# Stack rows of one load moved from adjacent partitions to every second partition, in an attention and butterfly-FFN kernel

## The chip, the cores and the metric

The kernel runs on one core of a Trainium2 chip. The metric is the device time of one execution in microseconds; the lower the better. Times of before are the median of three executions.

## The reference

The input `x` is 32 batches of 128 tokens with 256 features. One cross-attention and one feed-forward block are added to it, each after a layer norm:

```
x = x + xattn(layernorm(x), ctx, ctx, Wq, Wk, Wv, Wo, query_pos, key_pos, mask)
x = x + ffn(layernorm(x), W_exp, b_exp, up, up_bias, down, W_con, b_con, down_bias)

xattn: 16 heads of 16;  scores = Q K^T / 4 - slope[h] * (query_pos - key_pos), masked
       e = exp(scores - max);  attn = e / (1 + sum e);  out = (attn V) Wo^T
ffn:   h = x W_exp + b_exp;  h = butterfly(h, up);  h = gelu(h + up_bias)
       h = butterfly(h, down);  y = h W_con + b_con + down_bias
```

## The kernel before

The 32 batches are worked on in 8 groups of 4. The attention is a software pipeline of 11 steps (`FIRST_STEP` is -2, `LAST_STEP` is 8). In each step four groups are in flight: one takes the maxima of its scores (`maxima`), the one before it is attended (`attend`), the one after next gets its query projection (`project`), the next one its key and value projections (`value`). Every engine runs a program of its own over the same steps, and semaphores hold them together. From step 2 on the steps also carry pieces of work that turn the butterfly weights into two dense matrices: "down mixes" in steps 2 to 5, "up blocks" in step 6, "up mixes" in step 7, "products" in step 8. After the pipeline comes a second program block, the feed-forward part with those dense matrices, over 8 groups.

Scores are computed in bfloat16 with three-part splits. A query or key value is split into a high, a middle and a low part (L717, L861, L726, L617), the parts are stored to a scratch tensor in DRAM (`part_scr`, L486), and loaded back in another order as "stacks": `q_stack` and `k_stack` have 96 partitions of parts (six blocks of 16 rows, in which the three parts of a query meet the three parts of a key), then 6 rows of positions and ones, and 3 rows of maxima. TensorE contracts over 102 or 105 of these partitions (`score_half`, L1031), so the order of the 96 part rows does not matter as long as both stacks have the same one.

The SP engine issues all transfers, in one order. `load_stacks` (L489) issues, for each half of the heads, four DMAs per side: three that bring part rows (48, 32 and 16 rows of 8 KB, L508) and one that brings the 3 position rows (L511). The tuple of each piece is (first block of the stack, first block of the scratch, number of blocks):

```
for side, st, pieces in ((0, q_stack[r], [(0, 0, 3), (3, 0, 2), (5, 0, 1)]),
                         (1, k_stack[r], [(0, 0, 3), (3, 1, 2), (5, 2, 1)])):
```

`STACK_DMAS` is 8, and TensorE waits ahead of the maxima's scores for all eight of a half (`stack_in`, L1177), at score i = 0 for the first half and at i = 4 for the second. In a step the SP issues, in this order: the last maxima of `attend`, the next `x`, the parts of `value`, then the two halves of the stacks of `value` with moves of maxima between them (`move_max`, L520), masks (L551), the next context (L478), and the parts of `project` (L486). Three loads for the butterflies come between: `w_con` into `down_x` at the end of step 1 (L572), `up_factors` (L531) and `w_exp_t` (L535) in step 6, and `down_factors` (L575) at its end. ScalarE's first mix (`mix_start`, L741, activation at L751) waits for `w_con`.

Stacks of even groups lie in `attend_mem`, those of odd groups in `odd_stack_mem`. Steps -2 to 0 run with masks (L1026); after step 0 TensorE reads a register and takes one of two branches for the rest of the pipeline (L1239 to L1244).

Of the kernel before, what the change touches and what calls it, by code (L numbers as in the profile page):

```python
# [48 lines left out]
HEADS, HD = 16, 16  # L49
# [28 lines left out]
def build(nc, x, ctx_t, masks, pos, slopes, w_attn, w_exp_t, w_con, up_bias, out_bias,  # L78
# [4 lines left out]
    with ExitStack() as stack:  # L83
# [225 lines left out]
        def wait_apart(eng, s, value):  # L309

            if isinstance(value, int):
                wait(eng, s, value)
            else:
                eng.wait_ge(s, value)
                eng.sem_inc(waits_passed, 1)
# [137 lines left out]
        def use(s, name, g):  # L454

            return at(slot_table[s], name, g)
# [13 lines left out]
        with nc.Block() as block:  # L470
            @block.sync
            def _(sp):
# [16 lines left out]
                def load_stacks(g, attend, half):  # L489

                    r = g.start % 2
                    if half == 0:
                        if g.start == 0:
                            sp.wait_ge(pos_stored, 32)
                        if g.start == 1:
                            sp.wait_ge(w_split, 4)
                            load_ones(1)
                    for side in range(2):
                        wait_apart(sp, parts_stored[2 * side + half], 16 * (g.n + 1))
                    if attend is not None:  # L500

                        wait_apart(sp, bank_full[0][1], use(0, "exp", attend) + GB * (half + 1))
                    for side, st, pieces in ((0, q_stack[r], [(0, 0, 3), (3, 0, 2), (5, 0, 1)]),
                                             (1, k_stack[r], [(0, 0, 3), (3, 1, 2), (5, 2, 1)])):
                        scr = part_scr[r, side, half].rearrange("a (i h) n -> (a i) (h n)", h=HH)
                        to = st[:, half].rearrange("p h n -> p (h n)")
                        for row, first, n in pieces:
                            sp.dma_start(to[HD * row:HD * (row + n)], scr[HD * first:HD * (first + n)])\  # L508
                                .then_inc(stack_in[r][half], 16)
                        row = 6 * HD + (PARTS if side == 0 else 0)  # L510
                        sp.dma_start(to[row:row + PARTS],  # L511
                                     pos_scr[side, :, bass.ds(g.n, 1), half * HH:(half + 1) * HH].rearrange("a g h n -> a (g h n)"))\
                            .then_inc(stack_in[r][half], 16)
# [9 lines left out]
                def step(butterfly, maxima, attend, project, value):  # L523
# [16 lines left out]
                    if value:  # L540
                        load_stacks(value, attend, 0)
                    if maxima:
                        move_max(maxima, 1)
                    if value:
                        load_stacks(value, attend, 1)
# [31 lines left out]
                def load_ones(r):  # L577

                    for t, a, b in ((q_stack[r], 6 * HD, 6 * HD + PARTS), (k_stack[r], 6 * HD + PARTS, SCORE_ROWS_M)):
                        sp.dma_start(t[a:b].rearrange("p f h n -> p (f h n)"), ones[0:b - a, :]).then_inc(ones_in[r], 16)  # L580
# [853 lines left out]
```

## Time and profile before

| what | us |
|---|---|
| median of 3 runs | 532.82 (531.75 to 532.99) |
| the profiled execution | 533.5 |
| its span, first to last instruction | 531.7 |
| PE busy in the span | 460.1 (87%) |
| DVE, ACT, POOL busy | 321.5, 290.3, 179.7 |
| mean granted TensorE clock | 0.95 |

The span is taken from the profiled execution. The attention pipeline takes its first 340 us, the feed-forward part the rest. Names in the rows are those of memory regions, in which several tensors live at different times: `attend_mem` and `odd_stack_mem` are the stacks here, `project_mem` the projections, their parts, and the butterfly factors, and `down_x` the down matrix.

### The profile page before, as it was taken

The page shows a single profiled execution, that of the slowest core. Times are in us where ns is not written, and L with a number is a line of the kernel's source. Part 1 is how long each engine was busy: PE and PEld are TensorE (multiplying, and loading weights), DVE is VectorE, ACT ScalarE, POOL GpSimd, SP SyncE. Part 2 cuts the span into 40 slices and gives each one's busy share as a digit, 9 for nine tenths or more (in the row PEclk, how much of TensorE's full clock was granted, in tenths as well). Part 3 has the DMA queues.
Part 4 walks back from the last instruction along what each step waited for, and adds up shares of the span by engine and source line. Part 5 has one row for each costly group of instructions (what it writes and reads, how often), then busy time and mean ns, then how long its engine had stood idle before and what let it go on. Part 6 is the DMA issues. An engine that isn't in the chain of part 4 may idle for free. (4 is left out here: it accounts for less than half of the span.)

```text
span 531.7 us, 11116 instructions
## 1 busy us (share of the span) xinstructions
PE 460.1 (87%) x4202; PEld 387.1 (73%) x4202; DVE 321.5 (60%) x655; ACT 290.3 (55%) x534; POOL 179.7 (34%) x314
## 2 busy tenths in 40 slices
PE   0854849966999999999888689799999999999996
PEld 0633637855877878787665476689999899999985
DVE  5974937664688797867648654445444535544442
ACT  2551336625777686776448546446544554655351
POOL 4331524226657585773306600112030303203010
PEclk9976978996999999999998879999999999999999
DMA  8979997992897979799792000001010110101011
GB/s 294 288 199 195 286 186 237 197 258 107 176 233 204 198 234 191 210 190 254 214 194 58 4 1 2 0 2 39 0 39 0 39 39 0 39 0 39 1 39 41
DMA packets 30943, 65.56 MB, mean 123 GB/s; under 512 B 5186, under 2 KB 22338, under 8 KB 27458
## 3 DMA queue, kind: packets, MB, share of 16 engines
q1 hardware_dynamic: 30900, 64.97, 48.4%
q8 instruction: 29, 0.48, 0.4%
q14 instruction: 14, 0.11, 0.1%
HBM read 47.00 MB, written 17.56 MB: 121 GB/s over the span
## 5 line engine op out<-in xcount | busy, mean ns | idle before, releaser
L836 DVE TENSOR_REDUCE neg_max<-psum 128x4 f32<-128x512 f32 x128 | 81.9, 682 | 39.3 <-PE psum L1031 38.4
L1343 PEld LDWEIGHTS psum<-attend_mem,attend_mem 128*128 128x128 f32 x768 | 98.0, 191 | 3.3
L1343 PE MATMUL psum<-attend_mem,attend_mem 128*128 128x256 f32 x768 | 100.2, 283 | 0.0
L1297 DVE TENSOR_TENSOR attend_mem<-odd_stack_mem,attend_mem 128x512 fp32r<-128x512 f32 x64 | 48.4, 756 | 83.2 <-ACT attend_mem L1283 83.2
L1331 PE MATMUL psum<-project_mem,value_mem 128*128 128x512 f32 x384 | 96.2, 392 | 1.4 <-PEq L470 1.4
L1282 ACT ACTIVATE odd_stack_mem<-psum,hid_bias 128x512 f32<-128x512 f32 x64 | 44.2, 690 | 86.7 <-PE psum L1331 85.2
L1331 PEld LDWEIGHTS psum<-project_mem,value_mem 128*128 128x128 f32 x384 | 69.1, 189 | 13.7 <-issue 1.6
L686 ACT ACTIVATE exps_mem<-psum 128x512 f32<-128x512 f32 x128 | 68.8, 591 | 16.9 <-PE psum L1031 16.9
L1263 POOL TENSOR_TENSOR odd_stack_mem<-x_all,bias_sum 128x1024 f32<-128x1024 f32 x8 | 19.2, 2399 | 153.3 <-DMA out_x<-odd_stack_mem 134.4
L1031 PE MATMUL psum<-odd_stack_mem,odd_stack_mem 102*128 102x128 bf16 (+1 forms) x512 | 44.1, 229 | 12.4 <-ACT exps_mem L686 9.1
L1031 PE MATMUL psum<-attend_mem,attend_mem 102*128 102x128 bf16 (+1 forms) x512 | 45.4, 229 | 10.3 <-issue 7.1
L617 POOL TENSOR_TENSOR project_mem<-project_mem,project_mem 128x512 bf16<-128x512 f32 x32 | 37.5, 1183 | 37.6 <-ACT project_mem L726 37.6
L1031 PEld LDWEIGHTS psum<-attend_mem,attend_mem 102*128 102x128 bf16 (+1 forms) x512 | 33.3, 102 | 21.5 <-issue 14.3
L1031 PEld LDWEIGHTS psum<-odd_stack_mem,odd_stack_mem 102*128 102x128 bf16 (+1 forms) x512 | 32.8, 102 | 20.3 <-issue 16.1
L1283 ACT ACTIVATE attend_mem<-psum,hid_bias 128x512 fp32r<-128x512 f32 x64 | 43.7, 682 | 0.0
L643 POOL TENSOR_SCALAR down_x<-down_x,mixw 128x256 f32<-128x256 f32 x24 | 22.1, 932 | 30.4 <-ACT down_tmp L751 30.4
L1090 PE MATMUL psum<-project_mem,project_mem 128*128 128x512 f32 x96 | 28.5, 454 | 4.1 <-DVE project_mem L966 4.1
L694 ACT ACTIVATE heads_t<-psum 128x512 f32<-128x512 f32 x32 | 19.1, 598 | 22.0 <-PE psum L1046 22.0
L717 ACT ACTIVATE project_mem<-psum 128x512 bf16<-128x512 f32 x32 | 18.7, 594 | 21.9 <-PE psum L1090 21.9
L1090 PE MATMUL psum<-value_mem,project_mem 128*128 128x512 f32 x96 | 28.6, 439 | 0.0
L726 ACT ACTIVATE project_mem<-project_mem 128x512 bf16<-128x512 f32 x32 | 19.9, 630 | 15.9 <-DVE project_mem L861 15.9
L1090 PE MATMUL psum<-w_oh,exps_mem 128*128 128x256 f32 x128 | 25.1, 297 | 3.8 <-DVE exps_mem L972 2.3
(105 smaller groups left out, 748.3 us busy)
## 6 DMA issues: line engine op xcount, KB each, us to landing
part_scr<-project_mem SPq DMA_DIRECT2D x32, 384.0 KB, 6.5
attend_mem<-part_scr SPq DMA_DIRECT2D x16, 384.0 KB
odd_stack_mem<-part_scr SPq DMA_DIRECT2D x16, 384.0 KB
x_all<-in_x SPq DMA_DIRECT2D x8, 512.0 KB, 7.7
project_mem<-in_ctx_t SPq DMA_DIRECT2D x8, 512.0 KB, 9.7
value_mem<-in_masks SPq DMA_DIRECT2D x8, 512.0 KB, 9.1
attend_mem<-part_scr SPq DMA_DIRECT2D x16, 256.0 KB
odd_stack_mem<-part_scr SPq DMA_DIRECT2D x16, 256.0 KB
```

The source lines that it names most:

```text
L617: nc.gpsimd.tensor_tensor(part(n, 2), rest[:, n % 2], part(n, 1), ALU.subtract)\
L643: nc.gpsimd.tensor_scalar(ends[o], ends[1], second[o], None, ALU.mult).then_inc(mix_scaled, 1)
L686: nc.scalar.activation(exps[i % 2][:, 4 * q:4 * q + 4, :].rearrange("p h n -> p (h n)"), SLOT[0][:, q, :], ACT.Exp).then_inc(bank_free[0][ ...
L726: nc.scalar.activation(part(n, 1), rest[:, n % 2], ACT.Copy).then_inc(part2_done, 1)
L836: nc.vector.tensor_reduce(neg_max[:, n, b, 4 * q:4 * q + 4], SLOT[slot][:, q, :].rearrange("p (h n) -> p h n", n=P), AX_X, ALU.max, negate ...
L1031: last = nc.tensor.matmul(dst[:, j * P:(j + 1) * P], keep[0:rows, s, h, tok], move[0:rows, s, h, tok], start=(not with_masks and j == 0), ...
L1090: last = nc.tensor.matmul(dst, l, r_, start=(first_in_bank and i == 0), stop=(i == len(terms) - 1), skip_group_check=True)
L1282: nc.scalar.activation(gf[:, buf], HB[buf], ACT.Gelu, bias=hid_bias[:, c:c + 1])
L1283: nc.scalar.activation(gh[:, buf], HB[buf], ACT.Gelu, bias=hid_bias[:, c:c + 1])\
L1297: nc.vector.tensor_tensor(gl[:, buf], gf[:, buf], gh[:, buf].bitcast(F32), ALU.subtract)\
L1331: last = nc.tensor.matmul(HB[c % HID_BUFS], w[:, k, cols], t[:, k, :], start=(n == 0), stop=(n == 5))
L1343: last = nc.tensor.matmul(Y[b // 2][:, (b % 2) * DM:(b % 2 + 1) * DM], t[:, c % HID_BUFS, tok], w[:, c, :], start=(c == 0 and i == 0 and b ...
```

## The change

The part rows of one load no longer go to adjacent partitions. The 48 rows go to partitions 0, 2, ..., 94; the 32 rows to 33, 35, ..., 95; the 16 rows to 1, 3, ..., 31. Together they fill partitions 0 to 95 as before, and both stacks have the same order. Number, size, source and order of the DMAs stay as they are.

```
                         for row, first, n in pieces:
-                            sp.dma_start(to[HD * row:HD * (row + n)], scr[HD * first:HD * (first + n)])\
+                            at_row = {0: 0, 3: 2 * HD + 1, 5: 1}[row]
+                            sp.dma_start(to[at_row:at_row + 2 * HD * n - 1:2], scr[HD * first:HD * (first + n)])\
                                 .then_inc(stack_in[r][half], 16)
```

## Rows read from the trace of the kernel before

**Rows 1.** The page, 40 equal slices of 13.3 us, in tenths

```profile
PE   0854849966999999999888689799999999999996
...
DMA  8979997992897979799792000001010110101011
```

**Rows 2.** Windows of steps 3 to 5: busy per engine, clock, DMA share, GB/s

```profile
150.48:180.80 30.32, 29.19 (x365) 23.91 (x364) 24.26 (x53) 21.98 (x47) 20.62 (x39) 1.00 0.91 215
...
211.00:241.40 30.40, 29.48 (x368) 24.19 (x366) 24.89 (x53) 22.34 (x47) 20.62 (x39) 1.00 0.88 200
```

**Rows 3.** Timeline of PE: start, us, instruction, idle before and releaser

```profile
47.23 0.59 PE L1026 MATMUL psum<-mask_add,ident_bf 128*128 128x512 bf16 x1 [3.88 <-DMA attend_mem<-pos_scr]
...
56.45 0.39 PE L1026 MATMUL psum<-mask_add,ident_bf 128*128 128x512 bf16 x1 [0.29 <-DMA attend_mem<-pos_scr]
...
77.02 1.01 PE L1031 MATMUL psum<-attend_mem,attend_mem 105*128 105x128 bf16 x8 [7.12 <-issue]
...
83.14 1.64 PE L1090 MATMUL psum<-value_mem,project_mem 128*128 128x512 f32 x6
...
109.12 0.62 PE L1031 MATMUL psum<-odd_stack_mem,odd_stack_mem 105*128 105x128 bf16 x8
...
113.29 1.63 PE L1090 MATMUL psum<-value_mem,project_mem 128*128 128x512 f32 x6
...
124.41 1.01 PE L1031 MATMUL psum<-odd_stack_mem,odd_stack_mem 105*128 105x128 bf16 x8 [8.91 <-ACT exps_mem L686]
...
130.83 0.62 PE L1031 MATMUL psum<-odd_stack_mem,odd_stack_mem 105*128 105x128 bf16 x8
...
156.81 0.62 PE L1031 MATMUL psum<-attend_mem,attend_mem 105*128 105x128 bf16 x8
...
161.25 0.62 PE L1031 MATMUL psum<-attend_mem,attend_mem 105*128 105x128 bf16 x8
```

**Rows 4.** Windows, columns as in rows 2, stretches with and without stack loads

```profile
36.00:55.00 19.00, 11.52 (x52) 7.92 (x50) 11.39 (x17) 3.55 (x7) 3.07 (x7) 0.66 1.01 196
...
96.00:115.00 19.00, 18.62 (x180) 15.90 (x182) 13.93 (x26) 10.71 (x22) 4.55 (x8) 1.00 1.02 190
116.00:121.00 5.00, 0.00 (x0) 0.00 (x0) 0.00 (x0) 0.00 (x0) 0.00 (x0) 0.95 1.05 413
```

**Rows 5.** The page: DMA queues; DMA issues with KB each, us to landing

```profile
q8 instruction: 29, 0.48, 0.4%
...
attend_mem<-part_scr SPq DMA_DIRECT2D x16, 384.0 KB
...
project_mem<-in_w_exp_t SPq DMA_DIRECT2D x1, 1028.0 KB, 7.7
...
down_x<-in_w_con SPq DMA_DIRECT2D x1, 1024.0 KB, 10.7
```

**Rows 6.** Timelines of DVE, ACT and PE: what stands beside the waits

```profile
70.77 1.27 DVE L861 SCALAR_TENSOR_TENSOR project_mem<-psum,project_mem 128x512 f32<-128x512 f32 x2
...
122.88 0.91 ACT L751 ACTIVATE down_tmp<-down_x,mixw 128x256 f32<-128x256 f32 x2 [9.61 <-DMA down_x<-in_w_con]
...
253.75 0.20 DVE L881 TENSOR_TENSOR project_mem<-project_mem 128x32 f32<-128x32 f32 x1 [1.22 <-DMA project_mem<-in_up_factors]
...
255.19 0.40 PE L1031 MATMUL psum<-attend_mem,attend_mem 102*128 102x128 bf16 x4 [0.80 <-DVE neg_max L836]
```

**Rows 7.** Timeline of SP's queue: start and us of the issues

```profile
62.78 1.25 SPq L508 DMA_DIRECT2D odd_stack_mem<-part_scr  x3
...
112.13 1.56 SPq L572 DMA_DIRECT2D down_x<-in_w_con  x1
```

**Rows 8.** Windows, columns as in rows 2, after PE's two longest waits

```profile
77.00:83.00 6.00, 5.98 (x36) 4.84 (x37) 1.95 (x4) 2.27 (x6) 0.00 (x0) 0.51 1.01 210
...
124.00:130.00 6.00, 5.59 (x56) 4.60 (x60) 3.46 (x10) 4.83 (x10) 5.41 (x11) 0.50 0.01 3
```

## The prediction

> **What bounds the kernel now.** I read the 40 slices of the page first [rows 1]. PE is full in the feed-forward part (from 340 us on) and nearly full in the middle of the attention; its low digits stand in the first 150 us. The DMA digits are high over the same first 290 us and near nothing after. So a change of the stack loads can only act in the attention, and only where PE waits for what a DMA brings, directly or through another engine.
>
> The windows of the three middle steps come next [rows 2]: each lasts 30.2 to 30.4 us, with PE busy for 29.2 to 29.5 of them at full clock. There the loads, though the DMA share is 0.9, are hidden behind PE, and PE sets the pace. Then the timeline of PE in the early steps, read for the idle times ahead of an instruction [rows 3]. Three places stand out:
>
> - A, step 0: PE waits 3.88 us at 47.23 for the position rows, the last DMA of the first stack half, and 0.29 us at 56.45 for the second half.
> - B, step 1: PE stands idle for 7.12 us and starts at 77.02. The row says "issue": the profile shows no releaser.
> - C, step 2: PE waits 8.91 us until 124.41 for ScalarE's exponentials. ScalarE had itself waited 9.61 us, for the load of `w_con` [rows 6], because the mix that needs it stands ahead of the next exponentials in its program.
>
> The last view is the windows by what was on the DMA queues [rows 4]. While stacks are loaded the 16 DMA engines are fully busy (share 1.01 and 1.02) but move only 196 and 190 GB/s. Right after, from 116 to 121 us, the same engines, as busy, move 413 GB/s; what drains there are loads to and stores from all 128 partitions, `w_con` among them, whose rows are 8 KB as the stack rows are. The stack loads therefore run at half rate, and not for their row size. What is left as the difference is where their rows land.
>
> **The change, part by part.** No instruction and no DMA is added or removed; the 48, 32 and 16 rows of a load go to other partitions. SP's issues should cost as before (1.25 us for three [rows 7]). TensorE reads the same contiguous partitions. So the whole effect is the rate of 96 loads.
>
> One group's stacks are four times 384, 256, 128 and 24 KB, 3.24 MB. At 192 GB/s that is 16.9 us. Bounds for after: no better rate (16.9 us), and the 413 GB/s of a load to all partitions (7.9 us). I take about 300 GB/s, 11 us, since the 48 and the 32 rows now span 95 and 63 partitions, but the 16 rows only 31, and the position rows still go to three neighbours. That is a choice between the bounds, nearer to the upper rate.
>
> The Trainium skill's "SBUF — State Buffer" (Door 1: The DMA port swizzle) says that partitions 0 to 63 share eight of the sixteen ports on the DMA side, 64 to 127 the other eight, and that partitions 32 apart share one, at about 27 GB/s each. By it, as an estimate, the fullest port of a side's three loads gets 8, 4 and 4 rows of 8 KB now and 4, 2 and 2 afterwards: 4.8 and 2.4 us, a group in 19 and 9.6 us. The trace's half rate is near the first number; by the second the sum below would be some 20 us instead of 16.8.
>
> Now the three places, each in terms of the trace of before:
>
> A: the first half's transfers have landed at 47.2; at twice the rate or nearly, they would have by 43.3, when PE falls idle. Both waits go: 4.2 us (bounds 3.5 and 4.2). No other input of step 0 is late.
>
> B: here the stacks of group 1 are issued from 62.78 on [rows 7]; A's first half landed 12 us after its first issue, which from 62.78 gives 74.8, more with the maxima's moves between: close to 77.0. So I take B for a stack wait although the row doesn't say so. The next thing that PE needs is the bank that DVE empties until 72.04 [rows 6]. If everything else is in time, 77.02 - 72.04 = 5.0 us go; if B isn't the stacks' doing, none. Between the two stands the branch ahead of step 1, whose code must be fetched, through the same DMA engines (the instruction queue has 29 packets [rows 5]). I take 3.3 us.
>
> The clock: after B the granted clock is 0.51 for six microseconds [rows 8], the level of 1.2 GHz, where PE had stood still for 7 us before. The same run of work takes 83.14 - 77.02 = 6.1 us there and 113.29 - 109.12 = 4.2 us at full clock one step on [rows 3]: 1.9 us. With a wait of 3 to 4 us left it is open whether the clock falls; I count 1.0 of the 1.9.
>
> C: `w_con` is issued at 112.13 [rows 7] and lands 10.7 us later [rows 5], at 122.8, since until about 115 the queues are still draining stacks that were issued from 94 us on [rows 4]. Were those gone by 107, only the masks, the context and the parts would be ahead of it, most of them already moved. The 1028 KB of `w_exp_t` land in 7.7 us with half a megabyte of other traffic around it [rows 5]; 1 MB at 413 GB/s alone is 2.5 us. I take 5.2 us to landing, which brings ScalarE's start from 122.88 to 117.3: 5.5 us (bounds: 3.0 with 7.7 us to landing, 8.9 when the wait goes wholly). The clock, at 0.50 after the wait [rows 8], costs here 130.83 - 124.41 = 6.4 us against 161.25 - 156.81 = 4.4 us: 2.0 us, and I count all of it, as a wait under 4 us is left (bounds 0 and 2.0).
>
> D, step 6: DVE waits 1.22 us for `up_factors`, which come behind stacks, and PE waits 0.80 us for DVE right after [rows 6]. I count 0.8 us (bounds 0 and 1.0).
>
> In steps 3 to 5 and in the feed-forward part I cost the edit at nothing: PE's own work of 29.2 to 29.5 us a step hides the loads [rows 2]. Once the loads are shorter no transfer waits longer for its turn; the stall left in C is that of `w_con` itself.
>
> Sum: 4.2 + 3.3 + 1.0 + 5.5 + 2.0 + 0.8 = 16.8 us, from 3.5 + 0 + 0 + 3.0 + 0 + 0 = 6.5 to 4.2 + 5.0 + 1.9 + 8.9 + 2.0 + 1.0 = 23.0. The span of 531.7 becomes 514.9. The profiled execution took 533.5, 0.7 above the median of 532.8, so I take the sum from the median: 516.0.
>
> **The rivals.** *B is not the stacks' doing* (the forecast without its 4.3 us). For it: the row names no releaser, the first matmuls after the gap belong to the attended group, whose stacks landed long ago, and the branch is just there. Against it: the landing worked out above. Then 16.8 - 4.3 = 12.5 us: 520.3.
>
> *All stalls go.* The loads reach 400 GB/s, B was the stacks' doing wholly, and no clock is lost: up to 23 us, 510 us.
>
> *The rate stays.* The half rate could come from the number of rows in one load (48, 32, 16 instead of 128) and not from where they land; nothing in the trace has few rows over all partitions. Then nothing moves: 532.8. The Trainium skill speaks for it: "SBUF — State Buffer" (Can I just issue two DMAs to hit both halves?) says that only one transfer that spans all 128 partitions reaches all ports. By that the loads would stay as they are; no row here tells.
>
> *Slower.* The three loads of a side now lie interleaved instead of side by side. While one drains, the next starts on the engines that are free; before, it went to other partitions, now to the neighbours of the same ones. If this made the overlapping loads collide so that a group takes 19 us instead of 16.9, A's two waits grow by some 2 us, and `w_con` lands 2 us later: 4 us in sum, 536.8. It decides only if the collisions cost more than the spread of each load gives, that is from a rate under 192 GB/s on. I see no row for it; the share is already 1.01.
>
> **How the numbers follow.** The forecast gets 0.50, B without gain 0.24, all stalls gone 0.13, the rate stays 0.08, slower 0.05. The predicted time is that of the first, 516.0. Its own range is 512 to 519.5. The range reaches to the neighbours: 509 (all stalls gone) to 525 (B without gain and C at its lower bound, 533 - 8); what is left out is the two last cases and a little of the third, some 0.15 to 0.2. A difference of 0.3%, 1.6 us, is about what a measurement of this kernel can tell from no change. Faster by more than that: 0.87; within it: 0.08; slower: 0.05.
>
> **What would show it.** The windows while stacks are loaded should read about 300 GB/s instead of 190 to 196, at the same bytes, and the slow stretch should be 11 us long instead of 19. PE's wait for the position rows in step 0 should be gone; the idle time ahead of step 1 should be under 4 us; ScalarE's wait for `w_con` should be 3 to 5 us, and the clock after it 1.00. Steps 3 to 5 should last 30.3 us as before, and the feed-forward part 191 us. The prediction is wrong if the rate stays under 220 GB/s (then all of it falls), or if a wait of the same length stands at the same places with another releaser.

## The result, and the profile after

The changed kernel takes 525.32 us (median of 4, 525.01 to 525.79) against 532.41 us of the kernel before (4 runs, 531.75 to 532.99): ratio 0.9859, 95% interval 0.9833 to 0.9886. It is 7.1 us faster; 16.8 were forecast, and 525.32 lies just outside the range of 509 to 525. The spans of the two profiled executions are 531.7 and 523.3 us, 8.4 apart; the ledger below is made in spans.

The page of the kernel after, the lines that answer to [rows 1] and [rows 5]:

```profile
span 523.3 us, 11116 instructions
...
PE   0856879959999999999888678899999999999996
...
DMA  8969896973958769487930000001010010101011
...
down_x<-in_w_con SPq DMA_DIRECT2D x1, 1024.0 KB, 7.4
```

Its timeline of PE, the places that answer to [rows 3]:

```profile
45.01 0.59 PE L1027 MATMUL psum<-mask_add,ident_bf 128*128 128x512 bf16 x1 [1.68 <-DMA attend_mem<-pos_scr]
...
71.92 1.01 PE L1032 MATMUL psum<-attend_mem,attend_mem 105*128 105x128 bf16 x8 [3.91 <-issue]
...
78.20 1.63 PE L1091 MATMUL psum<-value_mem,project_mem 128*128 128x512 f32 x6
...
104.16 0.62 PE L1032 MATMUL psum<-odd_stack_mem,odd_stack_mem 105*128 105x128 bf16 x8
...
116.12 1.01 PE L1032 MATMUL psum<-odd_stack_mem,odd_stack_mem 105*128 105x128 bf16 x8 [5.58 <-ACT exps_mem L687]
...
122.59 0.62 PE L1032 MATMUL psum<-odd_stack_mem,odd_stack_mem 105*128 105x128 bf16 x8
...
142.18 0.63 PE L1032 MATMUL psum<-attend_mem,attend_mem 105*128 105x128 bf16 x8
```

All three waits are shorter, and none is gone: 3.88 to 1.68, 7.12 to 3.91, 8.91 to 5.58 us. ScalarE's wait for `w_con`, the cause of the third, went from 9.61 [rows 6] to 6.28 us:

```profile
114.59 0.91 ACT L752 ACTIVATE down_tmp<-down_x,mixw 128x256 f32<-128x256 f32 x2 [6.28 <-DMA down_x<-in_w_con]
```

Setting the same instruction of PE in both traces side by side gives the ledger:

| PE reaches | before | after | ahead by |
|---|---|---|---|
| step 0, first scores | 47.23 | 45.01 | 2.2 |
| step 1 | 77.02 | 71.92 | 5.1 |
| step 2 | 109.12 | 104.16 | 5.0 |
| step 2, behind the wait for ScalarE | 124.41 | 116.12 | 8.3 |
| step 3 | 150.48 | 142.18 | 8.3 |
| step 6 | 241.41 | 232.82 | 8.6 |
| step 7 | 276.36 | 267.15 | 9.2 |
| step 8 | 309.01 | 299.49 | 9.5 |
| feed-forward part | 340.37 | 331.95 | 8.4 |

Windows of the kernel after, with the columns of [rows 2]: the stacks of step 0, step 1 behind the wait, a stretch of 128-partition transfers, step 2 behind the wait, step 3, and a stack stretch of a middle step:

```profile
37.00:52.00 15.00, 9.10 (x39) 6.19 (x39) 9.42 (x13) 3.02 (x5) 2.35 (x3) 0.65 1.00 247
...
71.92:77.92 6.00, 6.00 (x36) 4.85 (x37) 1.95 (x4) 2.28 (x6) 0.63 (x1) 0.50 1.01 244
...
108.00:113.00 5.00, 2.54 (x32) 1.73 (x29) 2.55 (x5) 0.31 (x1) 0.00 (x0) 1.00 1.05 409
116.00:122.00 6.00, 5.88 (x60) 4.88 (x64) 3.70 (x11) 4.54 (x9) 5.33 (x12) 0.50 0.01 3
142.18:172.50 30.32, 29.41 (x370) 24.21 (x368) 24.81 (x54) 22.23 (x47) 20.64 (x39) 1.00 0.75 214
...
160.00:175.00 15.00, 14.58 (x138) 12.97 (x138) 11.12 (x21) 9.96 (x20) 9.49 (x19) 1.00 0.95 226
```

Three things are to be seen. The stack loads move 247 GB/s where they moved 196 [rows 4], while the transfers to all partitions still move 409. The clock is at 0.50 behind both waits, as before [rows 8]. And a middle step still lasts 30.3 us, though its DMA share fell from 0.91 [rows 2] to 0.75: there the gain in rate is worth nothing.

SP's timeline of the kernel after shows a cost that the forecast had put at nothing:

```profile
60.85 1.82 SPq L509 DMA_DIRECT2D odd_stack_mem<-part_scr  x3
62.71 0.46 SPq L512 DMA_DIRECT2D odd_stack_mem<-pos_scr  x1
```

Three part loads take 1.82 us to issue instead of 1.25 [rows 7]. The position load behind them takes 0.46 us; its median before was 0.30, and its own pattern is the same.

### The profile page after: what moved, and what is told of

It reads as the page before. It is cut to its first block and busy times, and to the rows that moved or that the text cites. A ratio compares the mean times of both kernels' runs of the same rounds, so it can differ in the third digit from the quotient of the medians.

```text
span 523.3 us, 11116 instructions
## 1 busy us (share of the span) xinstructions
PE 460.7 (88%) x4202; PEld 388.3 (74%) x4202; DVE 322.0 (62%) x655; ACT 289.9 (55%) x534; POOL 179.9 (34%) x314
## 5 line engine op out<-in xcount | busy, mean ns | idle before, releaser
L837 DVE TENSOR_REDUCE neg_max<-psum 128x4 f32<-128x512 f32 x128 | 81.9, 681 | 30.3 <-PE psum L1032 29.2
L1032 PEld LDWEIGHTS psum<-odd_stack_mem,odd_stack_mem 102*128 102x128 bf16 (+1 forms) x512 | 32.4, 102 | 16.6 <-issue 12.0
L1091 PE MATMUL psum<-project_mem,project_mem 128*128 128x512 f32 x96 | 27.4, 441 | 3.2 <-DVE project_mem L967 3.2
L1091 PE MATMUL psum<-w_oh,exps_mem 128*128 128x256 f32 x128 | 26.9, 311 | 3.8 <-DVE exps_mem L973 2.3
```

Of the source, the lines that this page charges most:

```text
L837: nc.vector.tensor_reduce(neg_max[:, n, b, 4 * q:4 * q + 4], SLOT[slot][:, q, :].rearrange("p (h n) -> p h n", n=P), AX_X, ALU.max, negate ...
L1032: last = nc.tensor.matmul(dst[:, j * P:(j + 1) * P], keep[0:rows, s, h, tok], move[0:rows, s, h, tok], start=(not with_masks and j == 0), ...
L1091: last = nc.tensor.matmul(dst, l, r_, start=(first_in_bank and i == 0), stop=(i == len(terms) - 1), skip_group_check=True)
```

## The experiments

Ratios are to the kernel before, run beside each edit on the same chip. Rates are also given divided by the DMA share, as speed while busy: 196 / 1.01 = 194 GB/s for stacks before, 247 for stacks after, 413 / 1.05 = 393 for transfers to all partitions [rows 4].

One thing disturbs every comparison of spans by a microsecond or two: the length of step 8, in which the DMA engines do next to nothing. Here it is in the kernels before and after, in e8 and in e3:

```profile
309.01:340.37 31.36, 25.04 (x291) 19.67 (x290) 18.48 (x42) 17.80 (x31) 1.64 (x3) 0.95 0.01 1
299.49:331.95 32.46, 25.52 (x290) 20.08 (x290) 18.48 (x42) 17.78 (x31) 1.63 (x3) 0.94 0.01 1
302.12:333.51 31.39, 25.07 (x292) 19.68 (x290) 18.50 (x42) 17.80 (x31) 1.64 (x3) 0.95 0.01 1
297.24:330.40 33.16, 26.66 (x290) 20.94 (x290) 18.48 (x42) 17.77 (x31) 1.63 (x3) 0.90 0.01 1
```

It lasts 31.1 us in e5 and f1, 31.4 in the kernel before, e1, e6, e7 and e8, 31.6 in f2, 32.4 or 32.5 in the changed kernel, e2 and f0, and 33.2 in e3, e4 and f3. It goes with the granted clock of the step (0.99 in the shortest, 0.90 in the longest) and not with the layout: e8 has the strided loads and 31.4, e3 the adjacent ones and 33.2. So the place that PE has reached at the start of step 3 is given below beside the spans: 150.48 us before and 142.18 after.

**e1: adjacent rows, other blocks.** 48 rows to partitions 32-79, 32 rows to 0-31, 16 rows to 80-95.

```
                         for row, first, n in pieces:
+                            row = {0: 2, 3: 0, 5: 5}[row]
                             sp.dma_start(to[HD * row:HD * (row + n)], ...
```

> The kernel before, adjacent partitions kept, but the loads of a side go to other blocks: 48 rows to 32-79, 32 rows to 0-31, 16 rows to 80-95. Nothing leaves the computation. Theory P (the rate is set by the fullest group of partitions that share a port): the fullest port gets 4, 4 and 4 rows instead of 8, 4 and 4 before and 4, 2 and 2 after, so the slow stretch reads between the two, some 215 to 230 GB/s, SP's three issues stay at 1.25 us as the pattern is contiguous, and the time lies between before and after, about 528 to 530. Theory S (only the stride between rows matters, or the lower half against the upper as a whole): 190 to 196 GB/s and 532 us.

526.95 us, ratio 0.9896 (0.9847 to 0.9946). Its windows in step 0 and in step 1, and its issues:

```profile
37.00:53.00 16.00, 9.29 (x39) 6.41 (x38) 9.22 (x12) 3.02 (x5) 2.26 (x2) 0.64 1.02 221
98.00:109.00 11.00, 10.62 (x79) 9.25 (x77) 8.24 (x15) 6.46 (x12) 3.57 (x3) 1.00 1.02 222
```

```profile
62.06 1.24 SPq L509 DMA_DIRECT2D odd_stack_mem<-part_scr  x3
63.34 0.30 SPq L512 DMA_DIRECT2D odd_stack_mem<-pos_scr  x1
```

The rate, 221 / 1.02 = 217 GB/s, is between 194 and 247, as theory P wanted it, with no stride at all. The issues cost what they did before, so the extra 0.6 us for three belongs to the stride. PE's three waits are 2.89, 4.44 and 6.54 us. The time was 1 us better than expected and its interval overlaps that of the changed kernel. In the traces PE reaches step 3 at 144.21 us, 2.0 behind the changed kernel; step 8 gives 1.1 of that back.

**e6: every fourth partition.** Three loads of 32 rows a side, rows i, i+4, ... over all 128 partitions.

```
-SCORE_ROWS = 6 * HD + 2 * PARTS
+SCORE_ROWS = 118          # SCORE_ROWS_M = 128
...
-                            sp.dma_start(to[HD * row:HD * (row + n)], scr[HD * first:HD * (first + n)])\
+                            sp.dma_start(to[row::4], scr[HD * first:HD * (first + n)])\
```

> The best spread that I can make of three loads a side: each of 32 rows, to every fourth partition over all 128 (rows i, i+4, ...), positions, ones and maxima on the partitions between; TensorE contracts over 118 and 128 partitions. The loads bring 64 of the 96 rows from the wrong place of the scratch, so the scores are not the reference's; bytes and number of DMAs are the same. SP waits once more for the ones ahead of the first stacks of each kind. 
523.57 us, ratio 0.9785 (0.9728 to 0.9843). Windows in step 0 and in two middle steps:

```profile
37.00:49.00 12.00, 7.95 (x36) 5.44 (x35) 8.40 (x11) 3.02 (x5) 2.27 (x2) 0.68 0.87 289
...
160.00:175.00 15.00, 14.58 (x129) 12.68 (x119) 10.38 (x19) 9.64 (x20) 8.11 (x14) 1.00 0.77 258
...
190.00:205.00 15.00, 14.58 (x131) 12.72 (x123) 10.51 (x21) 9.52 (x20) 8.26 (x15) 1.00 0.80 261
```

While busy the engines move 289 / 0.87 = 332 and 258 / 0.77 = 335 GB/s. So loads of 32 rows are not slow for being small, and theory P holds for the busy rate; 330 were expected of the stretch itself, and that missed with 289. The share in step 0 is well below 1 (0.87): the engines now run out of work. SP needs 10 us for the two halves' issues, which is the likely next limit.

This run also shows what the forecast's rate would have been worth. PE's wait at A is gone, and C's is not shorter than in the changed kernel: ScalarE gets `w_con` 7.9 us after its issue.

```profile
43.45 0.59 PE L1028 MATMUL psum<-mask_add,ident_bf 128*128 128x512 bf16 x1
```

```profile
114.08 0.91 ACT L753 ACTIVATE down_tmp<-down_x,mixw 128x256 f32<-128x256 f32 x2 [6.81 <-DMA down_x<-in_w_con]
```

PE reaches step 3 at 140.73 us, 1.5 ahead of the changed kernel; most of what the spans are further apart (520.9 against 523.3) is step 8. B can't be compared: SP's added wait for the ones puts the stacks of group 1 off by 2.1 us (62.97 against 60.85).

**e8: more issues.** The changed kernel with each position load cut into its three rows.

```
-                        sp.dma_start(to[row:row + PARTS], pos_scr[side, :, ...
+                        for i in range(PARTS):
+                            sp.dma_start(to[row + i:row + i + 1], pos_scr[side, i:i + 1, ...
```

> The changed kernel with each load of three position rows cut into three loads of one row: the same bytes, 12 DMAs a half instead of 8, which costs SP about 1.5 us more of issue time a half. Theory I (SP's issue, which the stride has made slower, limits the rate now): in step 0 the halves land 1.5 and 3 us later than 44.8 and 52.9, and the time rises by 2 us or more, to 527 or 528. Theory P (the issue is hidden behind the transfers): the second half lands at 53 as before, within 0.5 us, and the time stays within 1 us of 525.3.

526.55 us, ratio 0.9841 (0.9799 to 0.9884): by the times not told apart from the changed kernel. Its first scores and a middle stack stretch:

```profile
47.72 0.58 PE L1028 MATMUL psum<-mask_add,ident_bf 128*128 128x512 bf16 x1 [4.24 <-DMA attend_mem<-pos_scr]
```

```profile
160.00:175.00 15.00, 15.00 (x163) 13.20 (x160) 11.01 (x22) 10.12 (x22) 9.60 (x19) 1.00 0.78 213
```

The first half came 2.7 us later in step 0 (47.72 against 45.01), more than either theory said, and in the middle steps the share fell from 0.95 to 0.78 and the rate from 226 to 213 GB/s. While busy they were faster (273 against 238), for a reason that no run isolates; so the edit changes two things. PE reaches step 3 at 144.70 us, 2.5 behind the changed kernel, and step 8 gives 1.1 of it back. So more issues of the same bytes did hold back a half, as theory I has it, though by more than their issue time. It does not say how much of the changed kernel's rate the issues cost.

**e7: small position loads** from group 2 on.

```
+                        hs = HH if g.start < 2 else 1
-                        sp.dma_start(to[row:row + PARTS], ...half * HH:(half + 1) * HH]...
+                        sp.dma_start(to[row:row + PARTS, 0:hs * GT], ...half * HH:half * HH + hs]...
```

> The changed kernel, but from group 2 on the loads of the position rows bring one head of eight (24 KB become 3 KB; the scores of those groups lack their positions). Theory N (the three neighbouring position rows hold up the few DMA engines that carry them, and so the end of each stack half): from step 1's loads on, a half lands 1 us earlier or more, and w_con with it. Rival: under 0.3 us, the bytes only. Time 524 to 525.3.

522.36 us, ratio 0.9763 (0.9714 to 0.9812), more than expected; the wait for ScalarE in step 2 is 5.81 us, no shorter. A stack stretch of a middle step, and step 1 behind PE's wait:

```profile
160.00:175.00 15.00, 14.59 (x130) 12.70 (x119) 10.38 (x19) 9.66 (x21) 8.11 (x15) 1.00 0.89 252
```

```profile
71.67:77.67 6.00, 5.82 (x42) 4.46 (x43) 2.54 (x5) 2.45 (x6) 0.09 (x1) 0.72 1.00 233
```

The rate while busy is 283 GB/s against 238: the three neighbouring rows do hold the engines up. But middle steps hide that. Of the 2.2 us in the spans (521.1 against 523.3) 1.1 are step 8, and part of the rest is the clock in step 1: it is 0.72 in these six microseconds, where it was 0.50 in the changed kernel, behind a wait of 4.45 us, longer than the 3.91 there. Groups 0 and 1 were not edited, so this is not the edit's doing. `w_con` lands 7.7 us after its issue (106.02, 113.71), so it does not come sooner for the faster stacks either.

**e4 and e5: no branch ahead of step 1**, in the changed kernel and in the kernel before.

```
-                with pe.If(any_masked > 0):
-                    pipeline(pe, partial(step, True), 1)
-                with pe.Else():
-                    pipeline(pe, partial(step, False), 1)
+                pipeline(pe, partial(step, False), 1)
```

> The changed kernel without the branch ahead of step 1: TensorE runs the program without masks at once (the masked path is left out; with these inputs no row is masked). Theory F (the rest of the idle time ahead of step 1 is the branch and the fetch of its code): PE starts step 1 at 70.2 instead of 71.9, when DVE has emptied the bank, and the maxima's scores wait until the stack half lands at 72.4; 525.3 - 1 = 524 or so. Theory S (stack wait in another place): PE starts at 71.9 as before. If the clock does not fall, 2 us more are won.

> The kernel before without the branch ahead of step 1 (the masked path is left out; no row is masked here). Theory S (the stack half held PE there as well): PE starts the attended group's scores when DVE has emptied the bank, at about 72, then waits for the stack half until 76.8, and the time moves by 1 us or less: 531.5. Theory F (the fetch of the branch's code alone held PE): PE goes through step 1 from 72 on without a wait, 527 to 528.

e4: 523.96 us, ratio 0.9819 (0.9777 to 0.9861). e5: 533.24 us, ratio 0.9984 (0.9966 to 1.0002), no change. Step 1 on PE, first of e4, then of e5:

```profile
69.51 0.90 PE L1032 MATMUL psum<-attend_mem,attend_mem 105*128 105x128 bf16 x8 [1.68 <-DVE project_mem L862]
...
72.51 1.04 PE L1032 MATMUL psum<-odd_stack_mem,odd_stack_mem 102*128 102x128 bf16 x8 [2.09 <-DMA odd_stack_mem<-pos_scr]
```

```profile
72.27 0.91 PE L1031 MATMUL psum<-attend_mem,attend_mem 105*128 105x128 bf16 x8 [1.68 <-DVE project_mem L861]
...
77.58 1.03 PE L1031 MATMUL psum<-odd_stack_mem,odd_stack_mem 102*128 102x128 bf16 x8 [4.41 <-DMA odd_stack_mem<-pos_scr]
```

Place B had two gates one behind the other that opened at nearly the same time. The branch held the attended group's scores, which need no new stack; with it gone they start when DVE is done. But the maxima's scores behind them then wait for the stack half, until 77.58 before and 72.51 after, within 0.3 us of where they start with the branch in after (72.72) and within the same in before (77.82). So the "issue" row was the branch, and behind it the stacks held PE all the same.

The branch's own length is not fixed, and it may hang on the stack loads too. The instruction queue `q8` brings pieces of 16 KB. Two of them start at 71.7 us in the kernel before and take 2.4 us each; one starts at 68.7 in the changed kernel and takes 1.3. PE starts 2.9 and 2.0 us after they end. That these pieces are the branch's code, and that they wait among the stack loads, fits these numbers, but the trace does not say whose code they are.

**e2 and e3: `w_con` early**, in the changed kernel and in the kernel before.

```
                     if project and project.start + 1 < G:
                         load_x(project.n + 1, (project.start + 1) % 2)
+                    if maxima and maxima.start == 1:
+                        sp.dma_start(down_x[:], w_con).then_inc(wc_in, 16)
...
-                    if maxima and maxima.start == 1:
-                        sp.dma_start(down_x[:], w_con).then_inc(wc_in, 16)
```

> The changed kernel, with w_con issued in step 1 right after the load of x, when the queues are nearly empty, instead of at the end of the step. Theory C (the wait of ScalarE for w_con is all that holds step 2): the 5.6 us of PE idle time go, and the half clock after it (2.0 us): 525.3 - 7.6 = 517.7 us. Rival: the stacks of that step come 2.5 us later behind w_con and something else waits: 521 or more.

> The kernel before with the same early w_con. Theory C: 8.9 us idle and 2.0 us of half clock go: 532.4 - 10.9 = 521.5 us, and the changed layout is then worth only its gains in steps 0 and 1, some 4 to 5 us. Rival: the slow stacks, delayed by w_con, hold PE at a new place, 525 or more.

e2: 517.37 us, ratio 0.9690 (0.9647 to 0.9733). e3: 523.63 us, ratio 0.9798 (0.9724 to 0.9872); its runs scatter from 518.6 to 525.7. The first mix of e2 on ScalarE has no wait any more:

```profile
108.43 0.90 ACT L752 ACTIVATE down_tmp<-down_x,mixw 128x256 f32<-128x256 f32 x2
```

Theory C holds for e2 (7.1 us in the spans, 523.3 to 516.2; 7.7 at step 3, which it reaches at 134.51; 7.6 expected) and for e3 (9.9 us in the spans, 531.7 to 521.8; 11.8 at step 3, reached at 138.67; 10.9 expected). With `w_con` out of the way the layout is worth 138.67 - 134.51 = 4.2 us at step 3 instead of 8.3: about half of its gain was that `w_con` came earlier. In the spans it is 5.6 instead of 8.4, as step 8 was long in e3.

**f0 to f3, run together.** f0 is the changed kernel again. f1 adds to e2 that the position loads go first; f2 is the same with e1's layout; f3 is f1 with the branch ahead of step 0.

```
+                    for side, st in ((0, q_stack[r]), (1, k_stack[r])):      # f1, f2, f3
+                        ...the position load of this side...
                     for side in range(2):
                         wait_apart(sp, parts_stored[2 * side + half], 16 * (g.n + 1))
...
-                step(True, None, *groups(0))                                 # f3
...
-                    pipeline(pe, partial(step, False), 1)                    # f3, and the masked path
+                    pipeline(pe, partial(step, False))
```

> The changed kernel once more, unedited, so that the next three are compared with it on the same chip: ratio to the kernel before 0.986, as it was.

> The changed kernel with w_con issued early, and the two position loads of a half issued ahead of the wait for the stored parts instead of behind each side's part rows. Theory I (part of a half's time is SP's issue, 0.46 us for each position load, which now lies in time that SP waits anyway): the half lands about 0.9 us earlier in step 0 and PE's wait of 1.7 to 2.3 us there falls to about 1; step 1 starts with the branch's fetch and gains nothing more. Ratio to the kernel before 0.967 to 0.968, against 0.969 with w_con early alone. Theory P (ports alone): the position rows go first instead of last and the end of the half does not move by more than 0.3 us.

> The layout of adjacent rows in other blocks (48 rows to 32-79, 32 to 0-31, 16 to 80-95), w_con early, positions first. With w_con out of the way the layout counts in steps 0 and 1 alone, where this one landed its first half 1.4 us later than the changed kernel did (46.2 against 44.8). Theory P: 1.5 to 2 us slower than the previous kernel. Rival: the cheaper issues of the contiguous pattern make up for it, within 0.5 us.

> As f1_positions_first, with the branch over masked rows taken ahead of step 0 instead of step 1, so that step 0 too runs without its mask matmuls. Theory F (code fetch holds PE at the branch for 2 to 4 us): the fetch now falls into the time in which PE waits for the first stacks, PE starts step 0 at 45 to 46.5 and step 1 when DVE has emptied the bank; the 16 mask matmuls of step 0 go too, some 2 us where PE is not held by DVE. 3 to 5 us less than f1: ratio 0.959 to 0.963. Rival: the stacks of group 1 hold PE in step 1 then, and under 2 us are won.

f0: 525.70 us, ratio 0.9874 (0.9836 to 0.9912), the first measurement again. f1: 518.26, ratio 0.9733 (0.9693 to 0.9772). f2: 519.37, ratio 0.9749 (0.9711 to 0.9786), by the times not told apart from f1; in the traces it is 3.0 us behind at step 3 (138.73 against 135.73). None of that is in step 0, where 1.4 were expected (first scores at 46.33 against 46.38, at 204 and 227 GB/s); 2.6 are there when PE starts step 1 (76.34 against 73.74). f3: 523.28, ratio 0.9819 (0.9781 to 0.9857). First scores of step 0, in f1 and in f3:

```profile
46.38 0.59 PE L1028 MATMUL psum<-mask_add,ident_bf 128*128 128x512 bf16 x1 [2.83 <-DMA attend_mem<-part_scr]
```

```profile
53.86 1.01 PE L1033 MATMUL psum<-attend_mem,attend_mem 102*128 102x128 bf16 x8 [10.23 <-issue]
```

f1 took 0.9 us of issues out of the way of the parts and its first wait did not shrink: 2.83 us against 2.30 in e2. That speaks for the transfers as the limit in step 0 and not the issues, though f1 also puts the position rows first, and e8 speaks the other way. f3 was a miss: placed there, the branch costs 10.2 us of PE idle time, and no run took apart what these consist of. A 16 KB piece of `q8` starts 7.2 us after PE fell idle there (50.8 against 43.6), lands at 52.1, and PE starts 1.8 us after that, while the DMA share is 1.01: it looks as if the code had waited for the stacks. e2, without further edits, has the lowest ratio of all: it beats both kernels.

## Why the prediction was wrong

It had the direction right, and that the gain comes from the place of the rows and is made at these three waits. The size was too large, and not for one reason. Of the 8.4 us between forecast and ledger, the rate accounts for 2.0 at A, the landing of `w_con` for 2.2, the two clock terms for 3.0, and step 8 for 1.1.

**The first step that failed: "I take about 300 GB/s, 11 us".** Measured were 247 GB/s in step 0 and 226 in a middle step; 3.24 MB take 13.1 us at 247. Between the bounds of 192 and 413 the choice went too near the upper one, although two facts of the edit spoke for less: the 16 rows span only 31 partitions, and partitions 96 to 127 get no part rows. e6 shows what a spread over everything gives (332 while busy), e1 shows a smaller step (217), e7 that the position rows take their share (283 instead of 238 while busy). But e6, with 289 GB/s in step 0, takes 523.57 us; even without the 2.1 us of its added wait that is over 521, so a right rate alone would not have given 516.

**The second: "I take 5.2 us to landing", since the masks, the context and the parts would be "most of them already moved".** SP's timeline of the kernel after:

```profile
103.12 0.37 SPq L552 DMA_DIRECT2D value_mem<-in_masks  x1
103.60 0.36 SPq L478 DMA_DIRECT2D project_mem<-in_ctx_t  x1
105.68 1.44 SPq L486 DMA_DIRECT2D part_scr<-project_mem  x2
107.16 0.53 SPq L573 DMA_DIRECT2D down_x<-in_w_con  x1
```

They are issued only 4.0 to 1.5 us ahead of `w_con`, as in the kernel before, and A and B move all four forward together. With `w_con` they are 2.88 MB; as an estimate, that takes 7.1 us at the 409 GB/s of 108 to 113 us. 7.4 were measured, and 6.9 in f0, the same kernel. Faster stacks do not help: 7.9 us in e6 and 7.7 in e7.

By terms:

- A, 4.2 us: 2.2 measured, as the first half lands at 45.0 and not by 43.3. This is below the bound of 3.5.
- B, 3.3 us: 3.2 measured. The stacks held PE there, as said, but the branch opened at nearly the same time, which the forecast had as either-or. e5 puts it right: taking the branch away alone gives nothing. That the size came out so near is in part luck, as it was a choice between the bounds.
- C, 5.5 us: 3.3 measured, near the bound of 3.0.
- The clock, 1.0 and 2.0 us: nothing. The same runs of work take 78.20 - 71.92 = 6.3 us and 122.59 - 116.12 = 6.5 us at the level of 1.2 GHz, as before [rows 3]. The second term was counted on "a wait under 4 us is left"; 5.6 were left. The first failed with 3.9 left.
- D, 0.8 us: 0.6 between steps 6 and 7.
- "The feed-forward part and the middle steps: nothing": right for both. But step 8 takes 1.1 us longer after (340.37 - 309.01 = 31.4 against 331.95 - 299.49 = 32.5), with no stack load left in it. As e8, with the same strided loads, has 31.4, this goes with the clock in that step and not with the layout; why the clock falls at other places from one kernel to the next stays open.

In sum 2.2 + 3.2 + 3.3 + 0.6, less 1.1 in step 8, plus 0.2 in small shifts between, is the 8.4 us of the spans; 16.8 were forecast. The two clock terms and their 3 us should have stood in the upper bound alone.

**"SP's issues should cost as before"** was wrong too: 1.82 us for three against 1.25, and the position load behind them 0.46 against 0.30. f1 speaks against a cost in step 0, e8 for one; how large it is stays open. In the middle steps, where moves of maxima stand between the halves, the share falls to 0.95, but those steps hide it.

**The rivals.** "The rate stays" is refuted by e1: with the same loads, rows and bytes, and no stride, the rate goes with their place; and by e6, whose loads of 32 rows are the fastest. Before, in e1 and after, the three loads of a side fill the same 96 partitions in sum, so what counts is how each load by itself is spread. The Trainium skill's "SBUF — State Buffer" (Door 1: The DMA port swizzle) counts 8, 4, 4 rows on the fullest port before, 4, 2, 2 after; by the same count e1 has 4, 4, 4 and e6 2, 2, 2. The order of the rates while busy, 194, 217, 247, 332 GB/s, agrees; the halving of the time from before to after does not: 194 to 247 is a factor of 1.27. Its other rule (Can I just issue two DMAs to hit both halves?), by which only a transfer over all 128 partitions reaches all ports, does not keep loads over partitions 0 to 95 from getting faster. "Slower" did not come: the rate rose. "All stalls go" did not come either: all three waits are still there, and at the faster loads of e6 only A's is gone.

## What to carry to other kernels

When the DMA share is 1 and the rate is half of what other transfers reach in the same trace, look at which partitions the slow ones name: spreading the same rows gave 194 to 247 GB/s while busy here, and 332 over all 128. Then price only the waits that end on those transfers, and take the time to landing from a row with the same traffic around it, or from all bytes that are issued shortly ahead of it, not from its own bytes. A large load that is needed once, as `w_con`, belongs well ahead of its use: in e2 it is issued at 80 us and takes 9.7 us to land, longer than in either kernel, and at 108 nothing waits for it. Moving that one line was worth as much as the whole layout. And before a microsecond of the span is put down to an edit, look at whether the same steps gained it.

## What the runs showed of the hardware that was not expected

- A load whose destination steps by two partitions takes longer to issue, 0.6 us against 0.4, and so does the unchanged load right behind it (0.46 against 0.30). Without the stride (e1) both are as before.
- The wait ahead of a stretch does not price its clock: six microseconds at 0.50 behind 3.91 us of idle time in the changed kernel, and at 0.72 behind 4.45 us in e7.
- A branch of TensorE's program costs an idle time that changes with what surrounds it: 10.2 us ahead of step 0 (f3), 3.9 to 5.8 ahead of step 1 in the changed kernel, e2, f1 and f2, and nothing that shows in e6, where PE waited 1.73 us for DVE instead.
- The same work in step 8 takes PE 24.2 us at a granted clock of 0.99 and 26.7 at 0.90 (f1, e3), though neither edit changes the work of that step.
